# A transformer tower on one core: its couple loop regrouped and pipelined one couple deeper, position rows by one-hot products, expert softmax one group later

**Trace summary.** How to read it: one execution, slowest core, us unless ns; L and a number is a source line. 1 busy time by engine, 2 the same in 40 slices (tenths; PEclk the granted TensorE clock), 3 DMA queues, 4 the chain that set the end, 5 groups by cost and what they waited for, 6 DMA issues and landing times.

```text
span 369.4 us, 5661 instructions
## 1 busy us (share of the span) xinstructions
PE 247.5 (67%) x2293; PEld 145.5 (39%) x2293; DVE 171.0 (46%) x511; ACT 94.1 (25%) x209; POOL 63.8 (17%) x67
## 2 busy tenths in 40 slices
PE   0208977979696968786828397764376545538975
PEld 0206553637364646564513143321122211216735
DVE  6693879493947575656450902252020020432325
ACT  0202434444444443544411422202010020200020
POOL 5557735454332112000000000000000000000000
PEclk9999998979879898999966789988878878859989
DMA  5816883535444000000491949999999999999905
GB/s 87 235 43 159 291 301 128 164 136 132 168 111 170 0 2 2 0 2 3 159 428 60 370 160 422 414 415 424 415 415 425 412 420 415 296 410 406 352 3 170
DMA packets 23850, 84.26 MB, mean 228 GB/s; under 512 B 2864, under 2 KB 10064, under 8 KB 19664
## 3 DMA queue, kind: packets, MB, share of 16 engines
q1 hardware_dynamic: 17360, 77.78, 54.2%
q0 software_dynamic: 2688, 3.15, 4.2%
q10 hardware_dynamic: 3776, 2.97, 3.1%
HBM read 81.40 MB, written 2.49 MB: 227 GB/s over the span
## 4 chain that ended last, share of the span: by engine, by line
PE 40%; DMA 30%; DVE 21%; ACT 3%; issue 3%; POOL 1%; SPq 0%; DVEq 0%; ACTq 0%
PE psum L386 28%; DMA ring<-in_L_ffn_w_dram 28%; PE psum L236 7%; DVE ring L676 3%; DVE late L681 2%; DVE late L722 2%; PE psum L640 1%; PE psum L595 1%; DVE late L665 1%; DMA late<-in_L_tok_pos_table_dram,late 1%; PE psum L596 1%; DVE late L666 1%; DVE late L768 1%; DVE hidden L686 1%; DVE late L705 1%
## 5 line engine op out<-in xcount | busy, mean ns | idle before, releaser
L386 PE MATMUL psum<-ring 128*32 128x128 f32 (+7 forms) x900 | 80.6, 366 | 20.2 <-DVE ring L676 10.5
L386 PEld LDWEIGHTS psum<-ring 128*32 128x32 f32 (+4 forms) x900 | 51.3, 169 | 45.5 <-issue 18.0
L386 PE MATMUL psum<-ring,late 128*32 128x384 f32 x384 | 44.3, 625 | 29.5 <-DMA ring<-in_L_ffn_w_dram 19.6
L386 PE MATMUL psum<-ring,slots_t 128*32 128x384 f32 x384 | 42.3, 601 | 19.4 <-DMA ring<-in_L_ffn_w_dram 18.7
L236 PE MATMUL psum<-ident,late 128*128 128x128 f32 x120 | 21.9, 304 | 28.1 <-DVE late L722 14.0
L676 DVE SCALAR_TENSOR_TENSOR ring<-ring,late 128x512 f32<-128x512 f32 x48 | 37.4, 805 | 2.3 <-ACT ring L990 2.3
L386 PEld LDWEIGHTS psum<-ring,late 128*32 128x32 f32 x384 | 16.7, 136 | 53.5 <-issue 53.5
L904 DVE COPY late<-psum 128x384 f32<-128x384 f32 x8 | 7.6, 950 | 55.8 <-PE psum L386 55.8
L386 PEld LDWEIGHTS psum<-ring,slots_t 128*32 128x32 f32 x384 | 15.7, 132 | 44.2 <-issue 43.3
L386 PE MATMUL psum<-late 128*64 128x32 f32 (+3 forms) x320 | 30.2, 305 | 1.6 <-ACT late L999 0.7
L990 ACT ACTIVATE ring<-psum 128x512 f32<-128x512 f32 x48 | 26.1, 595 | 18.2 <-PE psum L386 18.2
(11 more groups left out here) (108 smaller groups left out, 254.5 us busy)
## 6 DMA issues: line engine op xcount, KB each, us to landing
ring<-in_L_ffn_w_dram SPq DMA_DIRECT2D x59, 1152.0 KB, 11.5
ring<-in_L_ffn_w_dram SPq DMA_DIRECT2D x8, 576.0 KB, 6.0
out_dram<-hidden SPq DMA_DIRECT2D x8, 192.0 KB, 2.0
late<-in_L_ffn_w_dram SPq DMA_DIRECT2D x1, 1152.0 KB, 13.5
slot_outputs<-late ACTq DMA_DIRECT2D x6, 96.0 KB, 6.0
late<-slot_outputs ACTq DMA_DIRECT2D x1, 576.0 KB, 9.1
late<-in_L_tok_tok_table_dram,late POOLq DMA_INDIRECT x16, 3.1
ring<-in_L_tok_type_table_dram SPq DMA_DIRECT2D x1, 192.0 KB, 3.5
```

The lines of the kernel that those rows point to most:

```text
L386: return pe.matmul(to, of, by, start=start, stop=stop, skip_group_check=True)
```

**Timings so far.**

| | before |
|---|---|
| median of 3 runs | 378.32 us (370.5 to 380.46) |
| profiled execution | 371.11 us, span 369.4 us |
| TensorE matmul busy | 247.5 us (67%), 2293 instructions |
| VectorE busy | 171.0 us (46%), 511 instructions |
| ScalarE busy | 94.1 us (25%) |
| GpSimd busy | 63.8 us (17%) |
| granted TensorE clock, mean | 0.88 of full speed |
| read from HBM | 81.40 MB, 227 GB/s over the span |
| chain that ended last | TensorE 40%, DMA 30%, VectorE 21% |

**Reference program.**

```python
h = layernorm(tok_table[x] + pos_table[x] + type_table[types]) * gamma + beta
# 12 heads of 16; scores (1 + s + s*s/2) from a Taylor exponential, causal, divided by the row's sum
h = h + linear_attention(layernorm(h), Wq, Wk, Wv, Wo)
# soft mixture of 64 experts, 192 -> 768 -> 192, one slot for each expert and sequence
xn = l2norm(layernorm(h)); logits = xn @ (scale * l2norm(phi))
d = softmax(logits, over tokens); c = softmax(logits, over experts)
h = h + c @ (gelu((d.T @ xn) @ w1 + b1) @ w2 + b2)
```

**Patch.**

- The couple loop has one pass more: attention of c, routing norms and logits of c - 1, dispatch softmax and slots of c - 2; couple c + 1's projections and first scores are done in pass c.
- TensorE's products are regrouped by the part of the array that they use. The projections of q, k and v stand together, split in quads of 32 columns, full ones, 64-row ones and padded ones. The products for routing slots go from eight to three, W_o from four to three, logits from four to three (zero blocks fill the wider operands).
- The norms' start value comes from a power of -0.5 on POOL, and one Newton step on VectorE follows. The routing table's norm becomes one factor, put on the logits as they are copied out of PSUM.
- Position and type rows of the first four couples come from products of one-hot matrices with the summed table instead of gathers.
- Centring uses `scalar_tensor_tensor`, and the zero blocks and one-hot matrices are new VectorE work ahead of the loop.
- The softmax over experts moves to the second group (`SOFT = 1`), and the first weights loaded ahead are issued right behind slot 7's W1.

Core of the diff:

```diff
+SOFT = 1
...
+                k = NB - 1 + slot
+                if slot == 0:
+                    sp.wait_ge(tok_landed[k][J - 1], 16)
+                elif k < NC:
+                    sp.wait_ge(emb_landed[k % NB], landed(k))
...
             load_w1(7, 7)
+            sp.dma_start(ahead, w1_pairs[SLOTS]).then_inc(ahead_loaded, 16)
             sp.wait_ge(yt_full, J * NC)
             load_w2(7, 7)
-            sp.wait_ge(ynt_full, NC)
-            sp.dma_start(ahead, w1_pairs[SLOTS]).then_inc(ahead_loaded, 16)
...
+            def power(c):
+                pool.wait_ge(var_ready, c + 1)
+                lo, hi = chain_columns(c)
+                pool.tensor_tensor(rs[:, lo:hi], var[:, lo:hi], neg_half[:, lo:hi], ALU.pow).then_inc(power_ready, 1)
...
+            for k in range(NB):
+                gather_tok(k)
+            gather_tok(NB)
             pool.wait_ge(pt_stored, 16)
-            gather_pos_type(2)
             pool.wait_ge(norm_loaded, 32)
-            for c in range(NC - 2):
+            normalise_embedding(2)
+            gather_pos_type(4)
+            gather_tok(5)
+            for c in range(NC + 1):
+                power(c)
                 if c + 3 < NC:
-                    gather_pos_type(c + 3)
-                if c + 4 < NC:
-                    gather_tok(c + 4)
-                normalise_embedding(c + 2)
+                    normalise_embedding(c + 3)
+                if c + 5 < NC:
+                    gather_pos_type(c + 5)
+                if c + 6 < NC:
+                    gather_tok(c + 6)
...
+            def project_quads(c):
                 pe.wait_ge(xat_ready, c + 1)
                 if c > 0:
                     pe.wait_ge(squared, 6 * c)
                 for n in range(2):
                     for j in range(J):
+                        for i in range(2):
+                            at = DB * j + 32 * i
+                            mm(psum[at:at + 32, 2, n * S:(n + 1) * S],
+                               w_a[:, j, n * D + P + 32 * i:n * D + P + 32 * (i + 1)], xa_t[:, 2 * j, :], n == 0, False)
+            def project_mains(c):
+                for j in range(J):
+                    for n in range(2):
                         mm(psum[:, j, n * S:(n + 1) * S], w_a[:, j, n * D:n * D + P], xa_t[:, 2 * j, :], n == 0, False)
+                    mm(psum[:, j, 2 * S:2 * S + D], xa_t[:, 2 * j, :], w_a[:, j, 2 * D:3 * D], False, False)
+            def project_rests(c):
                 for n in range(2):
                     for j in range(J):
                         mm(psum[:, j, n * S:(n + 1) * S], w_b[half(j), n * D:n * D + P], xa_t[half(j), 1, :],
                            False, True)
+                for j in range(J):
+                    ins = mm(psum[:, j, 2 * S:2 * S + D], xa_t[half(j), 1, :], w_b[half(j), 2 * D:3 * D], False, True)
+                ins.then_inc(v_full, 1)
...
+                    ins = mm(psum[:, 2, n * S:(n + 1) * S], w_pad[:, n, :], xa_t[:, 1, :], False, True)
...
-                for j in range(J):
-                    ins = mm(psum[:, XB + j, 0:D], yn_t[half(j), 1, :], w_o[half(j), 2, :], False, True)
-                ins.then_inc(wo_full, 1)
+                    mm(psum[:, NBK, j * D:(j + 1) * D], yn_t[:, 2 * j, :], w_o[:, j, :], j == 0, False)
+                mm(psum[:, NBK, 0:J * D], yn_t[:, 1, :], w_o_rest, False, True).then_inc(wo_full, 1)
...
             def logits(c):
                 if c == 0:
-                    pe.wait_ge(phi_ready, 1)
+                    pe.wait_ge(phi_loaded, 80)
                 pe.wait_ge(xnt_ready, c + 1)
                 for j in range(J):
-                    mm(psum[half(j), NBK, 0:S], phi_a[:, j, :], xn_t[:, 2 * j, :], True, False)
-                for j in range(J):
-                    ins = mm(psum[half(j), NBK, 0:S], phi_pad[:, j, :], xn_t[:, 1, :], False, True)
-                ins.then_inc(lt_full, 1)
...
+            def slots(c):
+                pe.wait_ge(dispt_ready, c + 1)
                 for k in range(KT1):
-                    for e in range(2):
-                        ins = mm(psum[half(e), MB, (k * J + j) * NPAIR:(k * J + j + 1) * NPAIR], xn[:, j, k:D:KT1],
-                                 disp_t[:, j * NE + e:(j + 1) * NE:2], True, True)
-                if j == J - 1:
-                    ins.then_inc(xs_full, 1)
-            pe.wait_ge(consts_ready, 4)
+                    ins = mm(psum[:, MB, k * P:(k + 1) * P], xn[:, :, k:D:KT1], disp_t, True, True)
+                ins.then_inc(xs_full, 1)
...
+            for b in range(J * NB):
+                ins = mm(psum[:, XB + b // 4, (b % 4) * S:(b % 4 + 1) * S], ident[0:B, b:b + 1].to_broadcast([B, P]),
+                         id_rows[0:B, 0:S], b % 4 == 0, True)
+                if b % 4 == 3:
+                    ins.then_inc(rows_spread, 1)
+            for k in range(NB):
+                pe.wait_ge(one_hot_ready, 2 * (k // 2 + 1))
+                for j in range(J):
+                    for t in range(2):
+                        ins = mm(psum[:, k, j * D:(j + 1) * D], one_hot[t][:, J * k + j, :], pt_sb[:, t, :],
+                                 j == 0 and t == 0, t == 1)
+                ins.then_inc(pos_full, 1)
...
+            scores(0, 0)
+            for c in range(NC + 2):
+                here, after = c < NC, c + 1 < NC
+                route, spread = 0 < c <= NC, c > 1
                 if here:
                     scores(c, 1)
+                if after:
+                    turn_xa(c + 1)
+                if route:
+                    project_out(c - 1)
+                if here:
+                    scores(c, 2)
+                    weigh(c, 0)
+                if after:
+                    project_quads(c + 1)
+                if spread:
+                    turn_dispatch(c - 2)
+                if after:
+                    project_mains(c + 1)
+                if spread:
+                    slots(c - 2)
+                if after:
+                    project_rests(c + 1)
+                if here:
+                    weigh(c, 1)
+                if after:
+                    project_pads(c + 1)
+                if route:
                     turn_xn(c - 1)
                 if here:
+                    turn_y(c, 0)
+                    turn_y(c, 1)
+                if after:
+                    scores(c + 1, 0)
+                if route:
                     logits(c - 1)
                 if here:
                     turn_yn(c)
...
+                if g == SOFT:
                     turn_logits()
...
+                if g == SOFT + 1:
+                    turn_combine()
...
+            def newton(y, v, t):
+                step(dve.scalar_tensor_tensor(out=t, in0=v, scalar=-0.5, in1=y, op0=ALU.mult, op1=ALU.mult))
+                step(dve.tensor_tensor(t, t, y, ALU.mult))
+                step(dve.scalar_tensor_tensor(out=y, in0=t, scalar=1.5, in1=y, op0=ALU.add, op1=ALU.mult))
...
+            def finish_norms(c, e, r):
+                lo, hi = chain_columns(c)
+                dve.wait_ge(power_ready, c + 1)
+                newton(rs[:, lo:hi], var[:, lo:hi], tmp[:, lo:hi])
...
+                return dve.scalar_tensor_tensor(out=out, in0=source, scalar=mv[:, at + j, 0:1],
+                                                in1=by.to_broadcast([P, D]), op0=ALU.subtract, op1=ALU.mult)
...
+            for i in range(NB // 2):
+                dve.wait_ge(rows_spread, i + 1)
+                for t in range(2):
+                    dve.tensor_scalar(one_hot[t][:, 4 * i:4 * (i + 1), :],
+                                      psum[:, XB + i, :].rearrange("p (b m) -> p b m", m=S), id_of[t], None,
+                                      ALU.is_equal).then_inc(one_hot_ready, 1)
...
+            def add_rows(k):
+                for j in range(J):
+                    dve.wait_ge(tok_landed[k][j], 16)
+                dve.wait_ge(pos_full, k + 1)
+                rows = emb[:, k].rearrange("p j d -> p (j d)")
+                dve.tensor_tensor(rows, rows, psum[:, k, 0:J * D], ALU.add).then_inc(pos_read, 1)
+                dve.wait_ge(pos_read, k + 1)
...
+            for c in range(NC + 2):
+                here, route, spread = c < NC, 0 < c <= NC, c > 1
+                e, a, r = (c + 3 if c + 3 < NC else None, c + 2 if c + 2 < NC else None, c - 1 if route else None)
+                if here:
+                    mask_scores(c, 0, 0)
+                    mask_scores(c, 0, 1)
+                if spread:
+                    dispatch_max(c - 2)
                 if here:
                     mask_scores(c, 1, 0)
                     mask_scores(c, 1, 1)
+                if spread:
+                    dispatch_norm(c - 2)
+                if c <= NC:
+                    variances(e, a, r)
+                    dve.sem_inc(var_ready, 1)
                 if here:
                     mask_scores(c, 2, 0)
                     mask_scores(c, 2, 1)
+                if c <= NC:
+                    finish_norms(c, e, r)
```

(185 more changed lines are left out.)

268 lines of the change are left out of this document (102 added, 166 removed).

**Forecast.** It took the kernel to be bound by the way to the couple loop's end, then by nearly full DMA of expert weights. Terms summed to about 29 us: 371.11 to 342, plus 3 for slower runs, 345 us, range 330 to 364.

**Effect.** New time over old: 0.895, so faster.

The changed kernel takes 331.25 us (median of 6 runs, 329.8 to 332.11) where the kernel before took 370.69 us (median of 6 runs beside it). Of all 26 runs of the kernel before, five (377.72 to 381.06 us, two of them among these six) belong to a slower state of the same kernel and are left out of every comparison, which makes its median here 369.9 us. The ratio is 0.895, 95% interval 0.8917 to 0.8984: 38.7 us, or 10.5%, faster. One execution of each kernel was profiled, 371.11 and 329.8 us long; their spans, 369.4 and 328.1 us, are 41.3 us apart, 2.6 us more than the medians.

A forecast was written before the change was run, and what follows sets the result against it.

The forecast's parts named there:

- 26 us from the loop: Couple loop: 15 us a couple instead of 18.7, a gain of 3.7 us each, 26 us for seven couples.
- 3 from the start: Start: position gather took 5.22 us on the chain; one-hot steps give part back, so a 3 us gain.
- 3.5 from the softmax: Expert softmax leaves the first group: 1.24, 1.24 and 1.06 us go from the chain ahead of the next weights.
- -3 from the end: The extra pass at the end and ScalarE's four slot copies cost perhaps 3 us.
- The 3 us that it then added for the scatter of the times before: Allowance for slower runs among the times of before: 3 us on top of 342, giving 345 us.
- What shortens the way to the loop's end shortens the whole, nearly one for one.: Behind the couple loop, DMA is nearly full and the last two ring slots load only after the loop's attention.
- one more pass of slack: Couple loop: the extra pass lets the norm chain run beside the products; part of the 3.7 us a couple.
- Regrouped and merged products should take 2 us from TensorE's 15.5.: TensorE in the couple loop: estimated 2 us less of 15.5 us busy a couple, leaving about 13.
- With some waits I take 15 us a couple.: Couple loop: VectorE needing about 11 us and TensorE about 13, plus waits, gives 15 us instead of 18.7.
- VectorE's saved Newton steps: VectorE in the couple loop: about eight Newton steps of 0.18 us go; VectorE would then need about 11 us.
- The way to the other side: Loop: VectorE waits for POOL's power, clock 0.84 falls; couple over 18 us, 374 us; within 2% 0.11, slower 0.06.

**Why the prediction was right, and where its terms were off.**

The forecast was 345 us, 330 to 364, faster with 0.83; measured were 331.25 us, 1.25 us above the low end. Direction and mechanism held; the split of the gain did not. The sum was 26 us from the loop, 3 from the start, 3.5 from the softmax and -3 from the end; between the two profiled executions these stretches gave 35.4, 1.4, 5.8 and -1.3 us. The 3 us that it then added for the scatter of the times before were not needed: the six times of the changed kernel lie between 329.8 and 332.11 us.

1. *"What shortens the way to the loop's end shortens the whole, nearly one for one."* Right. From the first W2 load that waits for expert group 0 to the end both kernels take 152.7 us, so the 41.3 us between the profiled spans were all won ahead of it.

2. *The main cause is the order of the couple loop.* The prediction put 26 us on the loop, from less work and one more pass of slack together. The loop gave 35.4 us: 13.6 instead of 18.7 us a couple. With the new order kept, but the old products, the old reciprocal square root, the old centring and the old place of the softmax, the kernel took 340.0 us and a couple 14.1 us: about 30 of the 38.7 us stay, 4.6 of the 5.1 us a couple. In the old order TensorE and VectorE took turns: in the pass looked at, the chain stood on VectorE's norms and centring from 92.3 to 98.6 us, and then on products, part of them at half the clock. VectorE was busy 13.2 us and TensorE 16.2 us of a 19.9 us pass. In the new order they run side by side: 11.2 and 12.9 us of a 14.1 us pass. VectorE's 2 us less are part of what the order gives: its masks and the centring for attention no longer run beside GpSimd's `tensor_tensor` (mean 0.81 and 0.86 us before, 0.69 and 0.37 us in the new order, about 1.7 us a pass). Which single move of the order counts most (routing a pass later, projections and first scores a pass earlier, the sequence of TensorE's products) was not separated, nor the few things left in with it (the merged W_o, the routing table's norm as a factor, the start, the places of the loads).

3. *"Regrouped and merged products should take 2 us from TensorE's 15.5."* Wrong as a cause. The changed kernel with most of the old products took 330.95 us, no more than with the merged ones, and the kernel before with the merged ones took 377.4 us, no less than without. The 15.5 us were a 20 us window scaled to the mean couple of 18.7 us; whole passes in mid-loop took 19.9 us, with TensorE busy 16.2 us at a mean granted clock of 0.87. With the clock held at 1.00 in the old order the same products took at least 14.2 us a pass (66.10 us busy in four passes, less 9.4 us of added products), in the new order 12.9, and merged 12.7. So about 2 of the 3.3 us go with the clock, 1.3 with the order and the merged W_o, and the other merged products give 0.2.

4. *"With some waits I take 15 us a couple."* This term was too large: it added 2 us of waits to an estimated 13 us of TensorE work. TensorE has 12.7 us of work, and only 1.3 us a couple are left idle (63.59 of 70.00 us busy in five passes). That 13 came so close to 12.7 was luck: the merged products did not give the 2 us that it took off; the clock and the order gave them.

5. *VectorE's saved Newton steps.* Real, but small: with the bit trick and three steps back on VectorE the kernel took 334.5 us, 3.3 us more, 0.5 us a couple and not the 1.4 us that eight steps of 0.18 us add up to. GpSimd's power took 1 to 2.2 us itself, and VectorE partly waited for it (2.6 us in four waits between 50 and 135 us).

6. *The softmax out of the first group, 3.5 us.* Mis-sized: it was worth 6.3 us when only that was undone, 5.8 us between the two traces. The sum counted the reduction, the subtraction and the exponential. It left out that TensorE, after nearly 6 us of waiting, did W2's 48 records in 5.95 us instead of 4.08, at a granted clock of 0.68 against 1.00. The load of the GELU's table, 1.28 us, also stood in the chain behind the exponential, and lies beside VectorE's work now. The chain, TensorE and the window of its W2 records before, then that window after:

```profile
208.66 1.28 ACT L1069
210.73 5.95 PE L386 MATMUL psum<-ring,late 128*32 128x384 f32 x48 [5.95 <-ACT late L1069]
210.70:216.70 6.00, 5.97 (x49) 2.13 (x50) 1.88 (x2) 0.19 (x1) 0.00 (x0) 0.68 0.34 143
```

```profile
171.20:175.30 4.10, 4.04 (x52) 2.07 (x56) 0.00 (x0) 0.22 (x1) 0.00 (x0) 1.00 1.02 429
```

7. *Start and end.* The stretch with the one-hot position rows gave 1.4 us, not 3. The rows no longer wait for the position gather (5.22 us on the chain before), but the chain now waits 4.89 us for a token gather, and the first norms start only 1.5 us earlier. The longer end cost 1.3 us, not 3. Neither was undone by itself.

8. *The way to the other side: the denser loop lowers the clock.* The opposite happened: in mid-loop it rose from 0.84 to 1.00. Before, in the pass looked at, it fell to half from about 98.5 to 105.4 us, at the end of four windows of 1 us in which TensorE was busy 0.17 to 0.44; the mean of the pass was below 0.92 in five of the seven. With seven products a pass put into those gaps, whose result nobody reads, it stayed at 1.00. The Trainium skill, page "TensorE: Matmul & The Clock Gate", Part 1, says that a hardware monitor sets the clock by how busy the engine has recently been. The traces agree. Yet holding the clock moved the time by only 0.4% (368.7 us, interval of the ratio 0.9916 to 1.0004): VectorE's chain, 11.3 us in one piece, with the masks that TensorE waits for queued behind the norms, set the pass then. So the better clock does not by itself give the gain. But the new order seems to rest on it: by an estimate from its busy time, TensorE's 12.7 us would be 15.1 us at 0.84, longer than the whole couple of 13.6. How long a couple of the new order takes at a lower clock no run shows.

**What to carry to other kernels.**

When two engines are each busy two thirds to four fifths of a loop and neither is full, look for the chain that makes them take turns, and move its stages into different passes before saving instructions: here the order gave about 30 us, the saved norm steps 3 us and the merged products nothing. Busy time at a lowered clock is no measure of work, and neither is busy time in short bursts: the same products took 16.2, 14.2 and 12.9 us in three settings. And a step on the chain costs more than its own duration if an engine's clock drops while it waits.

**What the runs showed of the hardware that was not expected.**

- Instructions of VectorE and GpSimd took longer where a `tensor_tensor` on GpSimd ran beside them. `tensor_scalar` on 128x192 float32 in SBUF took 0.33 us with GpSimd idle (the pair at 158.09 us), 0.39 us beside GpSimd's `tensor_scalar` (97.80 us) and 0.82 us beside its `tensor_tensor` (98.51 us). The masks, `scalar_tensor_tensor` on 128x512, took 1.04 us there instead of 0.65, and GpSimd's `tensor_tensor` beside them 1.50 us instead of 1.00. In the passes looked at, the changed kernel's centring by `scalar_tensor_tensor`, 0.41 us, never met a `tensor_tensor` on GpSimd, so the two ways of centring were not compared there.

VectorE and GpSimd in the timeline of the kernel before:

```profile
97.80 0.78 DVE L722 TENSOR_SCALAR late<-hidden,late 128x192 f32<-128x192 f32 x2
98.51 1.64 DVE L722 TENSOR_SCALAR ring<-hidden,late 128x192 f32<-128x192 f32 x2
100.07 2.08 DVE L676 SCALAR_TENSOR_TENSOR ring<-ring,late 128x512 f32<-128x512 f32 x2
...
158.09 0.66 DVE L722 TENSOR_SCALAR ring<-hidden,late 128x192 f32<-128x192 f32 x2
```

```profile
97.87 1.08 POOL L348 TENSOR_SCALAR hidden<-late 128x192 f32<-128x192 f32 x2 [9.70 <-DVE late L718]
99.04 0.99 POOL L352 TENSOR_TENSOR hidden<-hidden,late 128x384 f32<-128x384 f32 x1
100.11 1.50 POOL L354 TENSOR_TENSOR hidden<-hidden,late 128x384 f32<-128x384 f32 x1
```

And VectorE in the new order with the other changes undone:

```profile
85.68 1.29 DVE L731 SCALAR_TENSOR_TENSOR ring<-ring,late 128x512 f32<-128x512 f32 x2
...
89.24 0.66 DVE L804 TENSOR_SCALAR ring<-hidden,late 128x192 f32<-128x192 f32 x2
```

- More products can cost nothing, and fewer need not save time: seven useless products a pass left the time where it was (368.7 us), and with merged products in the old order the kernel took 377.4 us, at a lower clock in the last passes. Why the clock was lower there stays open.
- GpSimd's power on at most 128x8 elements took 1.0 to 2.2 us, as long as six to twelve of the small VectorE steps of 0.18 us; it replaced eight.
